# Layer 0 of a two-layer graph network: degree and type products once per four groups of edges

## What was changed

In layer 0, the degree products of single groups go: the places of all edges in their windows are worked out once at the start (`take_offsets`), a one-hot matrix of a whole quad is made by one VectorE instruction (`spot_degs`), and four products of 192 columns sum the degrees of a quad. The type products are made once per quad, 8 of 192 columns, in place of twice 8 of 96 (`products_0`), and added by `add_quad`. The lists of a unit are summed in a PSUM bank of their own (`unit_win_ps`), and the 13 lists are spread over the quad: 5 behind the first group, 4 behind the second, 4 at the end. The offsets of a group's chunks are loaded into TensorE's registers ahead, in two sets (`load_ahead`). The mean of a node batch moves from before its quad to between that quad's second and third group. Layer 1 keeps its order.

```diff
-        unit_win_ps = win_ps[1][:, 0:UNIT_W * types0]
+        unit_win_ps = deg_ps[1][:, 0:UNIT_W * types0]
+        off_ps = [win_ps[j // 2][:, j % 2 * BANK:j % 2 * BANK + tiles * P // 4] for j in range(4)]
+        goff_all_ps = prod_ps[:, 0:tiles * QUAD * GROUP]
...
+                        if listed and s4 == 0:
+                            copy_slots(q)
                             copy_keys(q, 0)
                         if after is not None:
                             sc.wait_ge(rows_used[l], pool_turn(l, q, s4) + 1)
                             sc.sem_inc(scalar_paced, 1)
                             stage(l, after, slot, 0)
+                        if listed and s4 == 1:
+                            copy_window_0(q, 0)
...
+                        if listed and s4 == 0:
+                            copy_lists(q, 0, 5)
+                        if within and not unit:
                             within()
                         if known(q) and q == quads:
                             copy_window(k, s)
+                        elif listed:
+                            if s4 > 0:
+                                copy_window_0(q, s4, unit)
+                        elif l == 0:
+                            copy_window_0(q, s4)
                         elif s == 1:
-                            if not unit or within:
-                                copy_window(k, 0)
-                            copy_window(k, 1, unit)
-                        if has_unit(l, q) and s4 == 1:
-                            unit_begin(q)
-                    def copy_window(k, t, unit=False):
+                            for t in range(2):
+                                copy_window(k, t)
+                        if within and unit:
+                            within()
+                        if listed and s4 == 1:
+                            copy_lists(q, 5, 9)
...
-                def load_firsts(g):
-                    pe.load(shifts, offset[0:1, bass.ds(g * GROUP, GROUP)])
-                    return [pe.snap(a, min_val=0, max_val=WINDOW - SPAN) for a in shifts]
-                def deg_sums(g, s, firsts):
-                    if not (known(g) and g < 2):
-                        pe.wait_ge(deg_added, 2 * (g - 1))
-                    pe.matmul(deg_ps[s][:, 0:WINDOW], ones_b[:, :], zeros_b[:, 0:WINDOW],
-                              start=True, stop=False, skip_group_check=True)
-                    for i in range(chunks_of(g)):
-                        ins = pe.matmul(deg_ps[s][:, bass.ds(firsts[i], SPAN)], ones_b[:, :], onehot[s][:, i, :],
-                                        start=False, stop=True, skip_group_check=True)
+                def load_firsts(g, s):
+                    pe.load(shifts[s], offset[0:1, bass.ds(g * GROUP, GROUP)])
+                    return [pe.snap(a, min_val=0, max_val=WINDOW - SPAN) for a in shifts[s]]
+                def spread_offsets():
+                    n = tiles * P // 4
+                    for j in range(4):
+                        pe.matmul(off_ps[j], ones_b[64:65, :], off16[:, j * n:(j + 1) * n], start=True, stop=True)
+                    pe.matmul(goff_all_ps, ones_b[64:65, :], goff, start=True, stop=True).then_inc(offsets_spread, 1)
+                def deg_sums(q, n=2 * QUAD):
+                    pe.wait_ge(deg_hot_ready, q + 1)
+                    if not (known(q) and q == 0):
+                        pe.wait_ge(deg_added, 2 * QUAD * q)
+                    for c in range(PART):
+                        ins = pe.matmul(deg_ps[0][:, 0:n * WIDTH], ones_b[:, :], deg_hot[:, 0:n, c, :],
+                                        start=c == 0, stop=c == PART - 1)
                     ins.then_inc(deg_summed, 1)
-                def sums(g, s4, q, before_rows=None):
+                def sums(g, s4, q, firsts=None):
                     s = s4 % 2
                     if not (known(g) and g < 2):
@@ -951,13 +966,10 @@
                     for b in range(WINDOW * r // BANK):
                         pe.matmul(win_ps[s][:, b * BANK:(b + 1) * BANK], zeros_b[:, 0:P], zeros_b[:, :],
                                   start=True, stop=False, skip_group_check=True)
-                    firsts = load_firsts(g)
+                    if firsts is None:
...
-                    if l == 0 and not (known(g) and g >= groups - 2):
-                        deg_sums(g, s, firsts)
-                    if before_rows:
-                        before_rows()
...
-                def unit_deg(g):
-                    pe.wait_ge(deg_added, 2 * (g - 1))
-                    for i in range(GROUP):
-                        ins = pe.matmul(deg_ps[1][:, 0:UNIT_W], ones16[:, :], unit_hot[:, i, :],
-                                        start=i == 0, stop=i == GROUP - 1)
-                    ins.then_inc(deg_summed, 1)
...
+                def sum_lists(q, first, last, after=None):
+                    for i in range(first, last):
                         get_list(q, i)
-                        if i == 1:
-                            spread_keys(q, 1)
-                        if i == 5:
-                            spread_keys(q, 2)
+                        if i in (1, 3, 7):
+                            spread_keys(q, (1, 2, 3)[(1, 3, 7).index(i)])
+                        if i == last - 1 and after:
+                            after()
                         if i > 0:
                             sum_list(q, i - 1)
-                def unit_end(q):
-                    for i in range(split_at, lists):
-                        get_list(q, i)
-                        if i == 9:
-                            spread_keys(q, 3)
-                        sum_list(q, i - 1)
-                    return sum_list(q, lists - 1)
+                    if last == lists:
+                        sum_list(q, lists - 1)
+                def products_0(q, part):
+                    if part == 0:
+                        pe.wait_ge(win_copied[l], QUAD * (q + 1))
+                        if not (known(q) and q == 0):
+                            pe.wait_ge(added[l], 2 * QUAD * q)
+                    for b in range(part * r // 2, (part + 1) * r // 2):
+                        ins = pe.matmul(prod_ps[:, 0:2 * QUAD * WIDTH], weights[l][:, b, :],
+                                        win_sb[:, b * 2 * QUAD * WIDTH:(b + 1) * 2 * QUAD * WIDTH],
+                                        start=b == 0, stop=b == r - 1)
+                    if part:
+                        ins.then_inc(prod_done[l], 1)
...
+                        if l == 0 and s4 == 0 and not (known(q) and q == 0):
+                            for part in range(2):
+                                products_0(q - 1, part)
+                        if l == 0 and s4 == 3:
+                            deg_sums(q)
...
+                    ahead = [None, None]
+                    def load_ahead(g):
+                        s = 1 if g[1] == 1 else 0
+                        ahead[s] = load_firsts(g[0], s)
+                    def unit_step(g, s4, q, within):
+                        if s4 == 0:
                             unit_move(q)
-                        if has_unit(l, q) and s4 == 1:
-                            unit_begin(q)
+                            products_0(q - 1, 0)
+                            load_ahead((g, 0))
+                            products_0(q - 1, 1)
+                            spread_keys(q, 0)
+                            sums(g, 0, q, ahead[0])
+                            sum_lists(q, 0, 5, lambda: load_ahead((g + 1, 1)))
+                        if s4 == 1:
+                            sums(g, 1, q, ahead[1])
+                            sum_lists(q, 5, 9, lambda: load_ahead((g + 1, 2)))
+                        if s4 == 2:
+                            sums(g, 2, q, ahead[0])
+                            unit_rank(q + 1)
+                        if s4 == 3:
+                            deg_sums(q)
+                            sum_lists(q, 9, lists)
+                        if within:
+                            within()
...
-                        v.tensor_tensor(onehot[s][:, :, :], counting(SPAN), along_chunks(rel_col, g, SPAN),
...
+                def add_quad(q, unit):
+                    at = load_nodes(2 * QUAD * q, 2 * QUAD)
+                    v.wait_ge(prod_done[l], q + 1)
+                    for h in range(2 * QUAD - (1 if unit else 0)):
+                        n = 2 if unit and h == 2 * QUAD - 2 else 1
+                        to = bass.ds(at[h], n * WIDTH)
+                        if not (known(q) and q == 0 and h == 0):
+                            v.wait_ge(added[l], 2 * QUAD * q + h)
+                        v.tensor_tensor(agg[:, to], agg[:, to], prod_ps[:, h * WIDTH:(h + n) * WIDTH], ALU.add
+                                        ).then_inc(added[l], n)
+                def spot_degs(q, n=2 * QUAD):
+                    v.tensor_tensor(deg_hot[:, 0:n, :, :].rearrange("p h c w -> p (h c) w"),
```

(145 more changed lines are left out.)

201 lines of the change are left out of this document (77 added, 124 removed).

## What the kernel has to compute

```python
# layer 0
h = jnp.einsum('nd,rdo->rno', x, W_rel)              # 8 types
agg = segment_sum(h[edge_type_8, src], dst)
deg = segment_sum(ones_like(dst), dst)
x = layernorm(x + relu(x @ W_self.T + b + agg / maximum(deg, 1)))
# layer 1
W = jnp.einsum('rb,bio->rio', w_comp, weight)        # 64 types from 16 bases
h = jnp.einsum('ni,rio->nro', x, W)
agg = segment_sum(h[src, edge_type_64] * edge_weight, dst)
x = layernorm(x + relu(agg + h_bias + x @ loop_weight))
```

## Baseline

| what | before |
|---|---|
| median of 3 runs | 4080.08 us (4062.46 to 4082.62) |
| profiled execution: time | 4067.91 us |
| profiled execution: span | 4066.1 us |
| TensorE matmul busy | 3395.3 us (84%) |
| VectorE busy | 1638.4 us (40%) |
| ScalarE busy | 867.7 us (21%) |
| Pool busy | 2809.1 us (69%) |
| mean granted TensorE clock | 0.761 |

### Profiler output for the unedited kernel

The page is one execution under the profiler, slowest core; times in us unless marked ns, Lnnn a source line. Parts: engine busy times, 40 slices in busy tenths (PEclk is TensorE's granted clock), DMA queues, the critical chain, the costliest instruction groups (busy, mean ns, idle before and its releaser), DMA issues.

```text
span 4066.1 us, 79837 instructions
## 1 busy us (share of the span) xinstructions
PE 3395.3 (84%) x24087; PEld 2644.1 (65%) x24425; DVE 1638.4 (40%) x4577; ACT 867.7 (21%) x2238; POOL 2809.1 (69%) x2861
## 2 busy tenths in 40 slices
PE   5799999899999999999677777777778777777876
PEld 4667767667666666666466666666666666666665
DVE  5344444444444454444433333333333333333332
ACT  1232332232332333333111111111111111111111
POOL 7766666566565566666477777777777777777775
PEclk6687887897887889887767767767767677676677
DMA  5211111111111111111122222222222222122221
GB/s 162 68 48 43 47 46 43 44 48 43 45 45 42 46 49 46 48 42 47 40 52 52 52 57 52 58 52 58 58 51 58 55 54 58 51 58 52 57 57 47
DMA packets 144283, 216.62 MB, mean 53 GB/s; under 512 B 49212, under 2 KB 97768, under 8 KB 144050
## 3 DMA queue, kind: packets, MB, share of 16 engines
q0 software_dynamic: 91136, 186.83, 18.1%
q10 hardware_dynamic: 33900, 16.84, 1.4%
q1 hardware_dynamic: 19014, 9.93, 0.9%
HBM read 205.71 MB, written 10.89 MB: 53 GB/s over the span
## 4 chain that ended last, share of the span: by engine, by line
PE 40%; POOL 32%; issue 19%; DVE 4%; DMA 2%; DVEq 2%; ACT 1%; POOLq 0%; ACTq 0%
POOL rows L539 32%; PE bank L965 11%; PE bank L1024 8%; PE bank L1068 7%; PE bank L1036 6%; PE bank L941 2%; DMA rows<-x,index 2%; PE bank L1012 1%; DVEq L1464 1%; PE bank L999 1%; DVE deg L1729 1%; PE bank L938 1%; DVE agg L1480 1%; DVE unit_sel L1561 1%; ACT win_sb L659 0%
## 5 line engine op out<-in xcount | busy, mean ns | idle before, releaser
L539 POOL DMA_INDIRECT rows<-x,index x1612 | 1571.5, 975 | 539.9 <-issue 481.5
L539 POOL DMA_INDIRECT rows<-x_dram,index x1236 | 1228.3, 994 | 692.6 <-issue 352.9
L965 PE MATMUL bank<-sel,rows 128*128 128x128 f32 (+1 forms) x5696 | 1076.5, 366 | 361.5 <-DMA rows<-x,index 332.4
L965 PEld LDWEIGHTS bank<-sel,rows 128*128 128x128 f32 x5696 | 1002.4, 273 | 505.5 <-issue 496.9
L1068 PEld LDWEIGHTS bank<-win_sb,w 128*128 128x128 f32 x4800 | 779.7, 252 | 143.5 <-issue 143.5
L1068 PE MATMUL bank<-win_sb,w 128*128 128x96 f32 x4800 | 841.9, 343 | 24.1 <-DVE y L1748 24.1
L1417 DVE TENSOR_SCALAR type_hot<-bank,lane_f 128x512 bf16<-128x512 f32 x404 | 284.4, 746 | 770.4 <-PE bank L912 770.4
L560 ACT CAST index<-src_col 128x4 uint32 (+1 forms) x718 | 137.8, 193 | 1958.2 <-PE bank L965 1954.3
L1024 PE MATMUL bank<-early,spot 128*128 128x384 bf16 x2303 | 509.6, 349 | 0.0
L1036 PE MATMUL bank<-unit_sel,unit_x 128*128 128x384 bf16 x1833 | 399.7, 329 | 12.6 <-DVE unit_sel L1561 5.3
L782 ACT CAST unit_x<-bank 128x384 bf16<-128x384 f32 x611 | 292.9, 479 | 428.6 <-PE bank L1024 427.4
(11 more groups left out here) (177 smaller groups left out, 1801.8 us busy)
## 6 DMA issues: line engine op xcount, KB each, us to landing
rows<-x,index POOLq DMA_INDIRECT x1612
rows<-x_dram,index POOLq DMA_INDIRECT x1236
type_row<-type_lin SPq DMA_DIRECT2D x202, 2.0 KB
x_key<-x_dram SPq DMA_DIRECT2D x1, 3120.0 KB
x_in<-x_dram ACTq DMA_DIRECT2D x12, 256.0 KB, 3.7
spot<-x_key ACTq DMA_DIRECT2D x12, 256.0 KB
x<-y_out ACTq DMA_DIRECT2D x12, 256.0 KB, 4.0
x_in<-x ACTq DMA_DIRECT2D x12, 256.0 KB
```

Source lines behind the costliest of these rows:

```text
L539: gp.indirect_dma_start(rows[slot][:, i, :], None, table, bass.IndirectOffsetOnAxis(index[slot][:, i:i + 1], 0)).then_inc(rows_landed[l][s ...
L965: ins = pe.matmul(win_ps[s][:, bass.ds(firsts[i] * r, SPAN * r)], rows[slot][:, i, :], sel[s][:, i * SPAN * r:(i + 1) * SPAN * r], start=F ...
```

## Timing with the edit

Faster: a run takes 7.0% less time than it did.

The changed kernel took 3794.03 us (median of 4 runs, 3790.85 to 3803.08) beside 4081.35 us for the kernel before: a ratio of 0.9303, 95% interval 0.9262 to 0.9344. The two executions that were profiled differ by 272 us (4067.91 and 3795.91 us); readings of the traces add up to that.

The account below looks back on a forecast made before the run. The prediction took TensorE's instruction list to bound layer 0, before and after: 4.9 us saved a quad, times 47, 230 us, less 20 us for the start and reciprocal. It predicted 3,870 us, between 3,790 and 3,970 us.

Parts of the forecast that it names:

- TensorE's own instruction list sets the pace: Layer 0 before the change: TensorE busy for 0.93 of the time, a quad with a unit taking 38.3 us.
- The sum of 4.9 us a quad: Layer 0 quads with a unit: total saving forecast, bringing a quad to 33.4 us; times 47, 230 us.
- the degree products: TensorE, per quad: about 2.7 us of short products go, an estimated 0.5 us comes back, 2.2 saved.
- The type products: TensorE, per quad: four eights of 96 columns become two eights of 192, saving about 1.4 us.
- The loads and the window copy: TensorE's waits for offset loads and window copy: 1.9 us a quad, of which perhaps 1.3 goes.
- TensorE stays the limit: Layer 0 after the change: a quad at 33.4 us, still above Pool's 30.6, so TensorE sets the pace.
- Pool's floor of 30.6 us: Pool, per quad: 24 gathers at about 1.27 us each, 995 ns busy and 0.29 us of issue between.
- The clock: TensorE: fewer short products and gaps may hold the clock up, another 1 to 2 us a quad.
- The 20 us taken off: Deduction from the gain for new offsets at the start and the reciprocal between the second and third group.
- Layer 1 unchanged: Layer 1 was to keep its order and its time.
- The rival, VectorE late for the lists: Layer 0: VectorE late for lists, each of 47 quads gaining 1 us in waits beyond savings: 4,125 us; slower given 0.04.
- the point of 3,870 us: Whole kernel: the predicted time, with faster given 0.93 and within half a per cent 0.03.

## Afterwards

### Why the range held and the reasons did not

The main cause of the 287 us is that the new order of the quad (four groups of edges, the last of them a unit with lists) no longer lets TensorE's clock fall, and that Pool's gathers then set the floor. In the kernel before, a usual quad took 37.6 us, and 13.7 us of it ran at 1.2 GHz, mostly after a stretch at the quad's end in which small rank products, a gap of 0.9 us and 8-column degree products followed each other. One quad of the same kernel with the same work and the same gap kept full clock and took 32.2 us, so the fall cost 5.4 us. Over all quads between 300 and 1500 us, rows at 1.2 GHz took 4.5 us a quad more than the same rows at 2.4 GHz, 2.0 in the changed kernel, and 0.6 in the changed kernel with the old work put back (estimates, row by row from the timelines). Adding four products of 512 columns of zeros at the quad's end in the kernel before made it 94 us faster. In the changed kernel the gathers take 32.2 us a quad, and gathering seven chunks of eight took 160 us off (3633.56 us).

The account, in mean lengths of a quad: 38.2 us before; 31.5 us with the new order, but short products and 96-column products on TensorE as of old, and seven gathers of eight; 28.9 us with those products taken out too; 32.2 us with all gathers, the changed kernel. Of the first step, 6.7 us, some 4.2 are the clock by the estimate above (4.5 less 0.3); the rest lies in shorter gaps and in short products that cost less in their new places, and was not followed further. The net 6.0 us times 47 quads is 282 us. Outside of these quads layer 0 became 10 us longer, 4 us ahead of them and 6.5 us behind, which gives the 272 us between the profiled executions.

Point by point:

- "TensorE's own instruction list sets the pace" before: right for the kernel before, but it was the list at a clock of 0.83. TensorE's busy time of 0.93 held slow products, and I took it for work.
- The sum of 4.9 us a quad (2.2 from degree products, 1.4 from type products, 1.3 from loads and window copy), taken as the gain with TensorE as the limit, is the step that failed. With the short products (zeros as data), the 96-column products and the late loads all put back into the changed kernel, it took 3788.49 us, no more than with them gone. Only with fewer gathers do they show, at least 2.7 us a quad (3758.91 beside 3633.56 us); where nothing but TensorE's list holds the quad, they are 3.3 us (29.6 beside 26.3 us).
- Term by term: the degree products cost 2.9 us a quad before and cost 0.45 now, 2.5 saved where the prediction had 2.2. The type products were sized too high for full clock: 32 of 96 columns took 3.81 us and 16 of 192 columns 2.87 us, 0.9 us saved and not 1.4. The loads and the window copy, priced at 1.9 us a quad of which 1.3 was to go, were read too high: of the 50.2 us of gaps between 600 and 1600 us, 12.4 were three long waits in quads with a node batch, which stay (15.4 us in the changed kernel), and each gap also held the window's zeroing product, some 0.2 us, of which the trace has no record. What there was of waiting was for the load and not for the copy: with the load moved ahead, the gap moved with it (0.91 us).
- "TensorE stays the limit", at 33.4 us above Pool's 30.6: wrong. TensorE's list came to 26.3 us in undisturbed quads, and Pool's gathers to 32.2.
- Pool's floor of 30.6 us (its own terms, 0.995 and 0.285 us, make 30.7): too low. The mean gather went from 995 to 1,045 ns, and the issue between two is 0.295 us when Pool does not wait. The longer ones lie over certain instructions of VectorE. Between 300 and 1500 us of the changed kernel, 185 gathers overlapped no VectorE instruction and took 0.945 us, none over 0.98; 443 overlapped a VectorE TENSOR_TENSOR with both inputs in SBUF (one-hots, lists) and took 1.139 us on average, 225 of them over 0.98; the other 263 overlapped only other VectorE instructions and took 0.946 us, 3 over 0.98. In the kernel before, 106 of 340 such gathers were over 0.98 us, 8 of 251 and none of 159. A gather of 2.19 us lies over two instructions with 512 columns a piece:

```profile
1025.71 2.19 POOL L541 DMA_INDIRECT rows<-x_dram,index  x1 [0.30 <-issue]
1025.80 1.29 DVE L1583 TENSOR_TENSOR rank_hot<-count,rank 128x512 f16<-128x512 f16 x2
...
1028.21 1.30 POOL L541 DMA_INDIRECT rows<-x_dram,index  x1 [0.31 <-issue]
...
1029.81 0.95 POOL L541 DMA_INDIRECT rows<-x_dram,index  x1 [0.30 <-issue]
```

  That the overlap is the cause is read from the traces, and no run tested it. The Trainium skill, "SBUF — State Buffer", section "SBUF: two separate sides", says that a VectorE instruction in a two-port mode keeps GpSimd from writing the descriptors of its DMAs, and that one with two SBUF inputs shuts out a GpSimd operation that reads SBUF. The trace agrees in that the slow gathers lie over instructions with two SBUF inputs; which of the gather's accesses is held up, no run here shows.
- The clock was named as a side effect, worth 1 to 2 us. It was the largest term, 5.4 us in a usual quad. The granted clock from 600 to 1000 us rose from 0.84 to 0.93 with the whole change, to 0.97 with the old work put back, to 0.98 with fewer gathers. It is lower in the changed kernel than in those two because TensorE again waits for rows, 1.8 to 4.4 us at a time, and runs some of the next sums slowly (3.53 us after a wait of 2.52 us); all six groups with sums over 3.3 us stood behind such a wait. The Trainium skill, "TensorE: Matmul & The Clock Gate", section "HAM oscillation — how this bites in real kernels", describes the same loss for loops that wait for a DMA in each round; here it was brought on in the kernel before without a wait for gathered rows.
- The 20 us taken off for the start and for the reciprocal inside the quad: the start and the end of layer 0 cost 10 us together (the first group's sums began 3.8 us later, 49.3 beside 45.5 us). What the reciprocal costs inside its quads was not followed.
- Layer 1 unchanged: right, 2086.4 and 2086.0 us.
- The rival, VectorE late for the lists: did not come as it was told. VectorE was busy for the same 1,638 us, and TensorE had no large wait for list selections; where VectorE did cost time was in Pool's longer gathers.

So the point of 3,870 us was near by luck: a gain too small for the clock and a gain of removed work that does not count under Pool's gathers met a floor 1.6 us a quad above the one that was reckoned, and the result lies 4 us inside the range. Which part of the new order keeps the clock up (the rank products behind the third group, the single long run of type products, the lists' own bank, or their spread) was not separated. Nor is it known why one quad kept its clock after the same stretch. That it is not the removed work is shown by putting the work back.

### What to carry to other kernels

Before adding up instructions to be removed, see at which clock they run: compare one repeated row (here 16 instructions, 1.99 or 3.67 us) through a period of the loop, and look at what TensorE did just before the slow ones. Placing small products and waits apart, between long products, was enough here for the whole gain, with nothing removed. And set each engine's floor beside the sum with its duration as it will be in the denser loop: Pool's gathers, at 80% of the old period by the old rows, became the new limit. When an experiment lightens one engine, see whether it is still busy throughout: with an eighth of the gathers gone, Pool still waited for only 23 of 1,200 us.

### What was not expected of the hardware

Added work made both kernels faster. Four zero products of 512 columns a quad took 94 us off the kernel before, with the granted clock up from 0.84 to 0.92 (600 to 1000 us). Zero products of 8 to 64 columns in each quad, put into the changed kernel, took 30 us off it, where the gathers fell from 1,042 to 1,016 ns. They overlapped VectorE's instructions with two SBUF inputs as often (471 of 909 gathers, 443 of 891 without the added work) but lost less by it (1.083 us beside 1.139 on average); why was not followed. And a fall of the clock outlasts what went before it: a thin stretch of about 2.6 us was followed by 13.7 us at 1.2 GHz, through nearly unbroken work (13.37 of 13.7 us busy).
